# A message-passing layer on one core: the opening and the passage between its two edge phases reordered

**Profiler page.** The page is one execution under the profiler, slowest core; times in us unless marked ns, Lnnn a source line. Parts: engine busy times, 40 slices in busy tenths (PEclk is TensorE's granted clock), DMA queues, the critical chain, the costliest instruction groups (busy, mean ns, idle before and its releaser), DMA issues.

```text
span 981.6 us, 15079 instructions
## 1 busy us (share of the span) xinstructions
PE 886.1 (90%) x4878; PEld 736.2 (75%) x4878; DVE 650.6 (66%) x1702; ACT 569.1 (58%) x1269; POOL 414.3 (42%) x438
## 2 busy tenths in 40 slices
PE   3999999999999999999999999999606879999993
PEld 2887788778778877888888888888605667787872
DVE  3456565565666556567877777767405987888986
ACT  3354345435434543544856767567215995998987
POOL 5753363454445336300466566566660001233322
PEclk9999999999999999999999999999857999999997
DMA  6959898799679669633488778776558975998996
GB/s 173 243 157 318 260 280 246 236 266 289 164 210 273 166 183 277 202 112 103 100 198 193 185 206 206 176 185 115 59 75 340 413 315 160 365 351 300 346 321 234
DMA packets 166052, 220.90 MB, mean 225 GB/s; under 512 B 63716, under 2 KB 128498, under 8 KB 165994
## 3 DMA queue, kind: packets, MB, share of 16 engines
q1 hardware_dynamic: 137128, 157.54, 50.5%
q0 software_dynamic: 23488, 38.42, 20.0%
q10 hardware_dynamic: 5378, 24.29, 6.0%
HBM read 130.43 MB, written 89.78 MB: 224 GB/s over the span
## 4 chain that ended last, share of the span: by engine, by line
PE 48%; DMA 19%; POOL 12%; DVE 11%; issue 6%; ACT 3%; SPq 0%; POOLq 0%; ACTq 0%; DVEq 0%
PE bank L893 23%; POOL node_table L466 11%; DMA node_table<-sums,cur 10%; PE bank L1242 8%; PE bank L901 7%; DMA rest<-node_table 5%; PE bank L875 4%; DVE unread_eq L684 4%; DMA rest<-in_x 3%; PE bank L1253 2%; DVE x L704 1%; DVE g_lo L666 1%; PE bank L1249 1%; PE bank L1215 1%; DVE g_hi L663 1%
## 5 line engine op out<-in xcount | busy, mean ns | idle before, releaser
L425 POOL DMA_INDIRECT land<-in_x,cur x196 | 193.7, 988 | 58.9 <-issue 52.1
L466 POOL DMA_INDIRECT node_table<-sums,cur x98 | 160.1, 1634 | 102.3 <-DMA node_table<-sums,cur 60.6
L653 DVE TENSOR_TENSOR x_lo<-bank,x_hi 128x512 fp32r<-128x512 f32 (+1 forms) x102 | 68.0, 668 | 90.1 <-ACT x L491 49.4
L893 PE MATMUL bank<-x_hi,w1m_hi 128*128 128x512 f32 (+1 forms) x300 | 122.6, 409 | 0.0
L893 PE MATMUL bank<-x_hi,w1h_hi 128*128 128x512 f32 (+1 forms) x300 | 121.4, 405 | 0.7 <-DVE x_lo L653 0.7
L487 ACT ACTIVATE x_hi<-bank 128x512 fp32r<-128x512 f32 (+1 forms) x102 | 59.3, 584 | 103.8 <-PE bank L875 103.8
L893 PE MATMUL bank<-x_lo,w1h_hi 128*128 128x512 f32 (+1 forms) x300 | 117.1, 390 | 0.0
L893 PE MATMUL bank<-x_hi,w1h_lo 128*128 128x512 f32 (+1 forms) x300 | 117.1, 390 | 0.0
L893 PE MATMUL bank<-x_hi,w1m_lo 128*128 128x512 f32 (+1 forms) x300 | 116.6, 389 | 0.0
L893 PE MATMUL bank<-x_lo,w1m_hi 128*128 128x512 f32 (+1 forms) x300 | 115.9, 386 | 0.0
L1242 PE MATMUL bank<-work,rest 128*128 128x128 f32 x680 | 88.0, 287 | 6.9 <-DMA rest<-in_x 3.9
(11 more groups left out here) (194 smaller groups left out, 2144.1 us busy)
## 6 DMA issues: line engine op xcount, KB each, us to landing
node_table<-zero SPq DMA_DIRECT2D x25, 1024.0 KB, 10.7
rest<-node_table SPq DMA_DIRECT2D x34, 640.0 KB, 11.3
rest<-in_x SPq DMA_DIRECT2D x32, 640.0 KB, 6.8
out_rows<-rest ACTq DMA_DIRECT2D x30, 640.0 KB
x_turned<-x SPq DMA_DIRECT2D x22, 768.0 KB, 4.2
x<-x_turned SPq DMA_DIRECT2D x22, 768.0 KB, 4.3
land<-in_edge_attr SPq DMA_DIRECT2D x96, 128.0 KB, 6.1
drow<-in_dst SPq DMA_DIRECT2D x48, 256.0 KB, 5.7
```

The lines of the kernel that those rows point to most:

```text
L425: pool.indirect_dma_start(out=land[0:r, slot, kind, t, :], out_offset=None, in_=x, in_offset=bass.IndirectOffsetOnAxis(ap=cur[0:r, slot, k ...
L466: pool.indirect_dma_start(out=table, out_offset=bass.IndirectOffsetOnAxis(ap=cur2[0:r, g % 2, t:t + 1], axis=0), in_=sums[0:r, g % 2, t, : ...
L653: dve.tensor_tensor(x_hl[1][:, k, 0:n], bank[:, TURN + k % 2, 0:n], x_hl[0][:, k, 0:n].bitcast(F32), ALU.subtract).then_inc(lo_ready, 1)
L893: last = pe.matmul(bank[:, first + c, 0:n], w[wi][:, k, c * P:(c + 1) * P], x_hl[vi][:, k, 0:n], start=(k == 0 and j == 0), stop=(k == KC ...
```

**Starting point.**

- time, median of 3 runs: 986.71 us (982.86 to 987.76)
- time of the profiled execution: 983.37 us
- its span in the profile: 981.6 us
- TensorE (PE) busy: 886.1 us, 90% of the span
- VectorE (DVE) busy: 650.6 us, 66%
- ScalarE (ACT) busy: 569.1 us, 58%
- GpSimd (POOL) busy: 414.3 us, 42%
- first matmul on edge data starts at: 22.04 us
- statistics of `h` are aggregated from: 458.71 us
- first scatter of sums starts at: 475.70 us
- last scatter of sums starts at: 734.33 us

**Reference program.**

```python
feat = concatenate([x[dst], x[src], edge_attr], axis=1)              # E x 768
h = silu(feat @ w_full1.T + b_full1) @ w_full2.T + b_full2
score = sigmoid(_bn(h, gamma_int, beta_int))                          # statistics over all E edges
m = silu(feat @ w_n1.T + b_n1) @ w_n2.T + b_n2
out = segment_sum(score * m, dst, num_segments=N)
y = relu(x + _bn(out, gamma_bn, beta_bn))                             # statistics over all N nodes
result = layernorm(x + y)
```

**Change tried.**

- Opening: the edge chunks of the layer-1 weights are turned last, behind the layer-2 weights. ScalarE runs Silu once on an unread column before the weights come. VectorE turns the first edges ahead of the split of the tail's `h`.
- First edge phase: in each pair VectorE counts the odd group of the pair before after the split of its `h`, and turns the pair's odd edges after that.
- Passage: `receivers` (where each row of sums is to be added) is computed before the last split, in the place of buffers kept through both phases; GpSimd's `iota` moves to the start. The last group's statistics are taken by halves of the features, each when its half of `h` is there. Sqrt, Sigmoid and Silu are each run on an unread column ahead of use. Scores are signalled by half. TensorE's layer-1 products of the first two pairs are cut in other chunks, and the first message and its sums stand ahead of the second pair's products.

```diff
@@ -266,8 +267,9 @@
 
         TURN, L2 = 4, 6
         FRONT, BACK = 0, 2
-        units_w = [(1, b, k) for b in range(2) for k in range(KC)] + \
-                  [(2, b, k) for b in range(2) for k in range(MC)]
+        units_w = [(1, b, k) for b in range(2) for k in range(KX)] + \
+                  [(2, b, k) for b in range(2) for k in range(MC)] + \
+                  [(1, b, k) for b in range(2) for k in range(KX, KC)]
         same_at = [sum(range(b + 1)) * P for b in range(TG)]
 
         def edge_banks(first):
@@ -397,7 +399,7 @@
                 if 1 <= g <= 3 * OUT:
                     i, q = divmod(g - 1, 3)
 
-                    sp.wait_ge(scored, 2 * i + 2)
+                    sp.wait_ge(scored, MC * (2 * i + 2))
                     sp.wait_ge(gmlo_ready, 2 * (2 * i) + 2)
                     sp.dma_start(units[:, home(U + i), q, :, :].rearrange("p c e -> p (c e)"), unit_dram[i, q]).then_inc(unit_in[i], 16)
                 if g == G - 2:
@@ -413,6 +415,7 @@
                                pattern=[[-1, P]], channel_multiplier=1).then_inc(c_ident, 1)
             pool.memset(zero[:, :], 0.0).then_inc(c_zero, 1)
             pool.memset(ones[:, :], 1.0).then_inc(c_ones, 1)
+            pool.iota(lane[:, :], pattern=[[P, TG]], base=N, channel_multiplier=1).then_inc(lane_made, 1)
 
             def gather(p, odd):
                 g, n = group(p, odd), at(p, odd)
@@ -449,8 +452,6 @@
                 gather(p + 1, 1)
 
 
-            pool.wait_ge(h_counted, G + 1)
-            pool.iota(lane[:, :, :], pattern=[[0, G + 1], [P, TG]], base=N, channel_multiplier=1).then_inc(lane_made, 1)
             pool.wait_ge(idx_step, 5)
             pool.wait_ge(zeroed, 16 * (G + 1))
             for g in range(G + 1):
@@ -469,6 +470,11 @@
             pool.wait_ge(added, 64 * G + 16 * len(TAIL))
 
         def edges_act(act):
+            def table_of(func, i):
+
+                act.activation(unread_act[:, i:i + 1], ident[:, 0:1], func)
+            act.wait_ge(c_ident, 2)
+            table_of(ACT.Silu, 0)
             for u, (layer, b, k) in enumerate(units_w):
                 act.wait_ge(w_turned, u + 1)
                 to = (w1hl if layer == 1 else w2hl)[b][0][:, k, :]
@@ -574,9 +580,8 @@
 
                     act.wait_ge(msg_ready, g - 1)
                 for c in range(MC):
-                    last = act.activation(score[:, g % 2, c, 0:n], h_at(g, home(r), is_odd(g), c), ACT.Sigmoid,
-                                          bias=h_shift[:, c:c + 1], scale=h_scale[:, c:c + 1])
-                last.then_inc(scored, 1)
+                    act.activation(score[:, g % 2, c, 0:n], h_at(g, home(r), is_odd(g), c), ACT.Sigmoid,
+                                   bias=h_shift[:, c:c + 1], scale=h_scale[:, c:c + 1]).then_inc(scored, 1)
 
             def high(g):
                 act.wait_ge(msg_turned, g + 1)
@@ -597,23 +602,30 @@
                 last.then_inc(sums_ready, 1)
 
             silu_of_h(NP - 1, 1)
+            table_of(ACT.Sqrt, 1)
             high_chunk(1, 0)
             high_chunk(1, 1)
             take_h(NP - 1, 1)
             high_chunk(1, 2)
             bn_std(act, h_mv[:, :, 1], bn1_var, bn1_std)
+            table_of(ACT.Sigmoid, 2)
             act.wait_ge(bn1, 4)
             score_of(0)
-            silu_of_b(0)
-            score_of(1)
+            table_of(ACT.Silu, 3)
             for r in range(NP):
                 a, b = 2 * r, 2 * r + 1
                 high(a)
+                if r == 0:
+                    silu_of_b(0)
+                    table_of(ACT.Sigmoid, 4)
+                    take_sums(a)
+                    score_of(b)
                 if r + 1 < NP:
                     for k in range(HALF, KC):
                         high_chunk(r + 1, k)
                 score_of(a + 2)
-                take_sums(a)
+                if r > 0:
+                    take_sums(a)
                 high(b)
                 if r + 2 < NP:
                     for k in range(HALF):
@@ -634,6 +646,9 @@
                 dve.tensor_copy(idx[:, i, 0:NT], bank[:, 0, i * P:i * P + NT]).then_inc(idx_ready, 1)
             dve.tensor_copy(dst_col[:, 0:NT], bank[:, 0, 0:NT]).then_inc(idx_ready, 1)
             dve.memset(earlier[:, :], 0.0).then_inc(idx_ready, 1)
+            dve.memset(dst_col[:, NT:(G + 1) * TG], 0.0).then_inc(idx_ready, 1)
+            dve.wait_ge(lane_made, 1)
+            dve.tensor_copy(lane_f[:, :], lane[:, :]).then_inc(idx_ready, 1)
             for u, (layer, b, k) in enumerate(units_w):
                 dve.wait_ge(w_hi, u + 1)
                 hl = (w1hl if layer == 1 else w2hl)[b]
@@ -706,17 +721,18 @@
 
             for k in range(KC):
                 rest_chunk(-1, 1, k, 0)
+            turn_edges(0, 0)
             split_h(-1, 1)
-            turn_edges(0, 0)
             for k in range(KC):
                 rest_chunk(0, 0, k, 0)
             dve.wait_ge(vec_in, 16 * 6)
             dve.wait_ge(c_mask, 2)
-            dve.wait_ge(idx_ready, 4)
+            dve.wait_ge(idx_ready, 6)
             for p in range(NP):
-                turn_edges(p, 1)
                 if p > 0:
                     split_h(p - 1, 1)
+                count_earlier(p - 1, 1)
+                turn_edges(p, 1)
                 split_h(p, 0)
                 for k in range(KC):
                     rest_chunk(p, 1, k, p < NP - 1)
@@ -726,10 +742,8 @@
                     turn_edges(p + 1, 0)
                     for k in range(KC):
                         rest_chunk(p + 1, 0, k, 0)
-                if p == 0:
-                    count_earlier(-1, 1)
                 count_earlier(p, 0)
-                count_earlier(p, 1)
+            count_earlier(NP - 1, 1)
 
 
             def low_chunk(r, k):
@@ -755,11 +769,11 @@
 
             def message(g):
                 n = width(g)
-                dve.wait_ge(scored, g + 1)
                 if g > 0:
 
                     dve.wait_ge(msg_turned, g)
                 for c in range(MC):
+                    dve.wait_ge(scored, MC * g + c + 1)
                     dve.wait_ge(l2m_done, 2 * g + c + 1)
                     last = dve.scalar_tensor_tensor(out=msg[:, c, 0:n], in0=bank[:, L2 + c, 0:n], scalar=b2c[:, M, c:c + 1],
                                                     in1=score[:, g % 2, c, 0:n], op0=ALU.add, op1=ALU.mult,
@@ -786,46 +800,63 @@
 
             def receivers():
 
-                dve.wait_ge(lane_made, 1)
+                dve.wait_ge(cur_ready, G + 1)
                 dve.wait_ge(counted, G + 1)
+                lanes = lane_f[:, :].unsqueeze(1).to_broadcast([P, G + 1, TG])
+
+                def by_group(v):
+                    return v.rearrange("p (g t) -> p g t", t=TG)
                 steps = [
-                    lambda: dve.tensor_copy(lane_f[:, :], lane[:, :, :].rearrange("p g t -> p (g t)")),
                     lambda: dve.tensor_scalar(earlier[:, :], earlier[:, :], 0.0, None, ALU.is_gt),
-                    lambda: dve.tensor_tensor(lane_f[:, 0:NT], lane_f[:, 0:NT], dst_col[:, 0:NT], ALU.subtract),
-                    lambda: dve.tensor_tensor(lane_f[:, 0:NT], lane_f[:, 0:NT], earlier[:, 0:NT], ALU.mult),
-                    lambda: dve.tensor_tensor(scatter_idx[:, 0:NT], lane_f[:, 0:NT], dst_col[:, 0:NT], ALU.add),
+                    lambda: dve.tensor_tensor(by_group(moved), lanes, by_group(dst_col[:, :]), ALU.subtract),
+                    lambda: dve.tensor_tensor(moved, moved, earlier[:, :], ALU.mult),
+                    lambda: dve.tensor_tensor(moved, moved, dst_col[:, :], ALU.add),
+                    lambda: dve.tensor_copy(scatter_idx, moved),
                 ]
                 for i, step in enumerate(steps):
                     step().then_inc(idx_step, 1)
                     dve.wait_ge(idx_step, i + 1)
 
+            def count_last():
+
+                dve.wait_ge(h_counted, G)
+                for c in range(MC):
+                    dve.wait_ge(taken_h, MC * G + c + 1)
+                    dve.bn_stats(h_stats[:, c, G * 6:G * 6 + 6], h_at(group(NP - 1, 1), home_first(NP - 1), 1, c)).then_inc(last_counted, 1)
+                    dve.wait_ge(last_counted, c + 1)
+                    dve.bn_aggr(h_mv[:, c, :], h_stats[:, c, :]).then_inc(stats_done, 1)
+
+            receivers()
             split_h(NP - 1, 1)
             split_m(0)
             low_chunk(1, 0)
-            low_chunk(1, 1)
-            count_h(NP - 1, 1)
-            dve.wait_ge(h_counted, G + 1)
-            for c in range(MC):
-                last = dve.bn_aggr(h_mv[:, c, :], h_stats[:, c, :])
-            last.then_inc(stats_done, 1)
-            dve.wait_ge(stats_done, 1)
+            count_last()
+            dve.wait_ge(stats_done, MC)
             bn_coefficients(dve, h_mv[:, :, 0], h_mv[:, :, 1], gamma_c[:, :], beta_c[:, :], h_scale[:, :],
                             h_shift[:, :], bn1, bn1_var, bn1_std)
+            low_chunk(1, 1)
             low_chunk(1, 2)
+            message(0)
```

(50 more changed lines are left out.)

**Effect.** The kernel now needs 1.2% less time.

The changed kernel takes 973.14 us (median of 4 runs) where the kernel before takes 985.56 us; the ratio is 0.9879, 95% interval 0.9846 to 0.9912. That is 12.4 us less. The four runs of the changed kernel were 970.64, 970.78, 975.50 and 976.57 us, and the profiled one is the second of these. Two slow executions, 1283.77 us of the kernel before and 4944.06 us in the last experiment, are left out of all ratios, which are taken over the other runs and not from the two medians. The profiled executions lie 12.6 us apart: spans of 969.0 and 981.6 us. Since both have the same landmarks, the gain can be cut into pieces that add up. A landmark is the start of an instruction; "first split" and "last split" are the starts of the Silu that feeds the first and the last split of a full group's `h`.

The account below looks back on a forecast made before the run. The prediction took the scatter stream to set the end, so only TensorE's gaps before the second group's sums could be won: 2.6 + 3.0 + 1.2 = 6.8 us, from 986.7 to 979.9 us; predicted 980 us, range 975.5 to 985.

Parts of the forecast that it names:

- the first phase's: First edge phase: second count of each pair moves behind the odd group's split, on which 3.7 us hang; 3.0 us back.
- the node phase's: Stage after the last scatter: it keeps its length, so no gain there.
- the term of 2.6 us: Start of the kernel: TensorE's waits for GpSimd's reordering (1.9 us) and x_lo (2.0 us) mostly go; 2.6 of 3.9 us.
- Passage: Between edge phases: first group's sums some 5 us sooner, mostly swallowed by the second group; 1.2 us won from TensorE's idle time.
- Scatter stream: Second edge phase, GpSimd's scatters: sets the end from the first message sums on and keeps its length.

Follow-up runs that it names:

- the last experiment: Sixteen unused columns (64 bytes in each partition) added to the kernel before, moving every later buffer: 983.40 us against 983.91 us, ratio 0.9989.

**Why the prediction was right in direction and wrong in size.**

The prediction was 980 us (975.5 to 985), 6.8 us less than before. Measured were 973.14 us against 985.56 us, 12.4 us less, below the range. Two terms failed: the first phase's, sized at 3.0 us where 6.7 us came back, and the node phase's, put at nothing where 3.1 us came. In the profiles the gain is 12.6 us, 5.8 us more than forecast: 3.7 from the first phase, 3.1 from the node phase and 0.4 from the scatter stream, less 0.8 in the opening and 0.6 in the passage. In what follows a split is VectorE's making of the high and low parts of a layer's values, and the first and the last split are those of the first edge phase's full groups.

**The main cause is the new order of VectorE's work in the first edge phase.** Before, VectorE counted earlier receivers for two groups and turned edges before it split the values that TensorE's next layer-2 product reads, and TensorE was held back once in each of 11 pairs. With this order alone changed the kernel took 978.39 instead of 984.91 us (ratio 0.992, interval 0.9894 to 0.9947), and the phase took 397.72 instead of 404.42 us, as in the changed kernel (397.74 us). The opening changed alone gave 1.0 us, and the passage changed together with the move of the buffers 2.3 us, so the three parts, which are the whole change, add up to 9.8 us by their medians. That lies within the interval of the 12.4 us (8.7 to 15.2 us); no run shows whether the parts give more together than apart.

**First phase: right mechanism, half the size.** The step said that the 3.7 us that the profile lists as TensorE's waits for `g_lo`, the low part from that split, would come back in part, 3.0 us. 6.7 us came back. The list sums only the time in which no matmul is drawn as running, and a matmul is drawn 0.39 us long where the next starts 0.23 us later. A wait listed as 0.27 us moved the starts by 0.54 us, which is what the pair's period fell by (34.64 to 34.11 us). The chain of waits had put VectorE's counts at 4% of the span, a sign that the phase didn't run at TensorE's pace alone.

**Opening: the term of 2.6 us is neither confirmed nor refuted.** It was made of a wait of 1.9 us for the reordered weights and one of 2.0 us for the low part of the first edges (`x_lo`), less what gathered rows would take back. The two profiles show 1.8 us. The first wait went and gave nothing: TensorE started 2.0 us sooner and took up the first full group's rows at 29.85 instead of 29.53 us, since they had landed only then. The 1.8 us are the second wait. With the opening alone changed TensorE waited 5.2 us for the same rows, and the kernel gained 1.0 us by the medians, with an interval from a gain of 4.7 us to a loss of 0.8. Profiles of kernels with the old opening reached the first split at 45.4 to 47.6 us, so the 45.39 us of the profile before were an early one, the only one in which the granted clock stayed at 1.00 from 24 to 28 us.

**Passage: right mechanism, smaller size.** The prediction said that the first group's sums would come some 5 us sooner and that the second group would swallow this but for 1.2 us. Measured from the last split on, with the passage alone changed: 4.7 us for the first group and 0.6 us for the second. The second group waits for its sums for 7.87 us, where it waited 4.03 us before. TensorE's recorded idle time in the passage fell by 1.35 us; why only 0.60 us of it reached the second group, no run shows.

**Scatter stream: right.** From the second group's first scatter to the last it took 246.67 us before and 246.23 us after; over all eight profiles it was 246.0 to 248.3 us. It is a chain of four scatters and the landing of the last, group after group, and nothing in the change touches it.

**"The node phase keeps its length": wrong.** It was 3.1 us shorter, though none of its instructions changed. The change keeps five unread columns ahead of nearly all buffers; with these columns alone the kernel took 981.16 instead of 984.91 us (ratio 0.9945, interval 0.992 to 0.9971), its node phase 244.2 us. They move `rest`, the buffer into which most of the table is read, onto a multiple of 256 bytes. The read of the table took 73.7 to 74.1 us in four kernels with `rest` there and 74.9 to 75.4 us in four with it elsewhere. That is some 1.2 us of the 3.1; the remainder is within what the node phase varies by between kernels (with only `rest` moved it was 247.3 us, as before), or belongs to another buffer's place; this is open. The Trainium skill, DMA: Bandwidth & Descriptors, section "How a descriptor splits into AXI transactions", says that a descriptor that starts on a multiple of 256 bytes is split into transactions of 256 bytes, and that one that doesn't has its first transaction start at the multiple below. `rest` is where the rows are written; that its start counts as the page's start does is an assumption. By it a row of 5120 bytes would take 20 transactions from a boundary and 21 from 32 or 224 bytes past one; that is an estimate from the page. The trace agrees in the direction, 411 to 413 against 406 to 408 GB/s. The same section counts beats of 32 bytes, by which a start 32 bytes past a boundary would cost 161 beats, hardly more than the 160 from a boundary, again an estimate; there the trace differs, with 408 GB/s and 74.9 us for that start.

**What to carry to other kernels.**

When an engine's records overlap, read a wait from the distance between starts, or from the period of a whole round, not from the idle time that is listed: here it was twice as long. In a round, put the work that another engine waits for ahead of work that only has to be done some time, even where the waiting engine seems 99% busy (297.4 of 300 us before). A wait that is taken away may only uncover the next one: TensorE started 2.0 us sooner and lost it again to gathered rows. And when a change adds a buffer, a stage that wasn't touched may change its time; compare it with a kernel that has only the buffer.

**What the runs showed of the hardware that was not expected.**

- The read of 39 tiles of 640 KB went at 411 to 413 GB/s with the receiving buffer on a multiple of 256 bytes in its partition and at 406 to 408 GB/s with it 224 or 32 bytes past one.
- In 5.2 us without a matmul TensorE's granted clock fell to 0.50 (1.2 GHz) and stayed there for the next 4 us; four transposes took 1.12 us, where they took 0.66 us after a wait of 0.64 us.
- The clock also fell without such a gap. In the changed kernel's profile it stood at 0.50 for some 3.4 us from about 21.5 us on, where TensorE's waits just before had been 1.0 and 0.7 us. In five profiles of kernels with the old opening it averaged 0.58 to 0.64 from 24 to 28 us, in the sixth, with the same work, 1.00. From the first matmul on edge data to the first full group TensorE took 8.90 or 8.91 us in the five and 7.49 us in the sixth.
- The first gathered rows of a full group let TensorE go on at 29.85 us in one execution and at 32.24 us in another, with the gathers issued in the same order and within 0.3 us at the same times; the old opening took 45.4 us in one profile and 46.6 to 47.6 us in five others, and 1.4 us of that go with the granted clock.
